# Edge stages of a two-layer graph network: one matmul for the high and low parts, degrees by a matmul of ones, one-hots in one operation

## The edit

The high and low parts lie side by side in one tensor, so that one matmul of 512 columns per tile sums both; the two halves of the result are added by TensorE when it turns the sums over (two accumulating matmuls with an identity in place of a transpose). The column of ones beside the high part goes; in the first layer two matmuls of ones with the selections count the edges, and VectorE reduces and adds the counts. ScalarE makes one chunk of the one-hots, VectorE the other three in a single tensor_tensor. The window sums use one PSUM bank for all pairs, in place of two by turns.

```diff
-HOT_ACT = 2
+HOT_ACT = 1
...
-        m_hi = s.sb("m_hi", [P, 2, GROUP, DIM + 2], F32R)
-        m_lo = s.sb("m_lo", [P, 2, GROUP, DIM], F32R)
+        m_parts = s.sb("m_parts", [P, 2, GROUP, 2, DIM], F32R)
+        m_hi, m_lo = m_parts[:, :, :, 0], m_parts[:, :, :, 1]
...
-        sums = [v[:, 0:DIM + 2] for v in small]
-        sums_t = [v[:, 512 - (DC + 1) * WIN:].rearrange("p (k n) -> p k n", n=WIN) for v in small]
+        sums = small[0]
+        sums_t = small[1][:, 0:(DC + 1) * WIN].rearrange("p (k n) -> p k n", n=WIN)
+        counts = small[1][:, DC * WIN:(DC + GROUP) * WIN]
...
-                    act.copy(sums_sb[:, q // 2], sums[q // 2][0:WIN, :]).then_inc(sums_copied, 1)
+                    act.copy(sums_sb[:], sums[0:WIN, :]).then_inc(sums_copied, 1)
...
-                dve.wait_ge(distances, HOT_ACT * (g + 1))
-
-                for c in range(HOT_ACT, RCHUNKS):
-                    ins = dve.tensor_scalar(hot[:, q % 2, c], typ[q % 2][:], K["type_of"][:, c:c + 1], None,
-                                            ALU.is_equal)
-                ins.then_inc(hot_done, 1)
+
+                dve.wait_ge(hot_act, g + 1)
+                rest = RCHUNKS - HOT_ACT
+                dve.tensor_tensor(hot[:, q % 2, HOT_ACT:], typ[q % 2][:].unsqueeze(1).to_broadcast([P, rest, GROUP * P]),
+                                  K["type_of"][:, HOT_ACT:].unsqueeze(2).to_broadcast([P, rest, GROUP * P]),
+                                  ALU.is_equal).then_inc(hot_done, 1)
...
-                    add(q // 2, acc_at - half_at, acc_at).then_inc(added, 1)
+                    if first:
+                        dve.tensor_reduce(counts_sb[:], counts.rearrange("p (t n) -> p n t", n=WIN), AX_X,
+                                          ALU.add).then_inc(counted, 1)
+                    ins = add(acc_at)
+                    if first:
+                        dve.wait_ge(counted, p + 1)
+                        ins = count(acc_at - half_at, counts_sb[:])
+                    ins.then_inc(added, 1)
...
-                pe.wait_ge(hot_act, g + 1)
...
-                        lhs = sel_at(q, t, P)
-                        pe.matmul(sums[q // 2][:], lhs, m_hi[:, q % 2, t, :], start=(q % 2 == 0 and t == 0), stop=False)
-                        ins = pe.matmul(sums[q // 2][:, 0:DIM], lhs, m_lo[:, q % 2, t, :], start=False,
-                                        stop=(q % 2 == 1 and t == GROUP - 1))
+                        ins = pe.matmul(sums[:], sel_at(q, t, P), m_parts[:, q % 2, t].rearrange("p a d -> p (a d)"),
+                                        start=(q % 2 == 0 and t == 0), stop=(q % 2 == 1 and t == GROUP - 1))
                     if q % 2 == 1:
                         ins.then_inc(summed, 1)
+                    if first and q % 2 == 1:
+
+                        for half in range(2):
+                            pe.matmul(counts, K["ones_r"][:], sel_at(q - 1 + half, 0, GROUP * WIN), start=(half == 0),
+                                      stop=(half == 1))
...
                     for k in range(DC):
-                        ins = pe.transpose(sums_t[q // 2][:, k, :], sums_sb[:, q // 2, k * P:(k + 1) * P],
-                                           K["ident"][0:WIN, 0:WIN])
-                    if first:
-                        ins = pe.transpose(sums_t[q // 2][:, DC, :],
-                                           sums_sb[:, q // 2, DIM:DIM + 1].to_broadcast([WIN, P]),
-                                           K["ident"][0:WIN, 0:WIN])
+
+                        for part in range(2):
+                            ins = pe.matmul(sums_t[:, k, :], sums_sb[:, part * DIM + k * P:part * DIM + (k + 1) * P],
+                                            K["ident"][0:WIN, 0:WIN], start=(part == 0), stop=(part == 1))
```

More of the change, by code:

```diff
@@ L413, in phase_edges @@
         rel_sb = xg[:, RING - RCHUNKS:RING, :]
-        m_hi = s.sb("m_hi", [P, 2, GROUP, DIM + 2], F32R)
-        m_lo = s.sb("m_lo", [P, 2, GROUP, DIM], F32R)
+        m_parts = s.sb("m_parts", [P, 2, GROUP, 2, DIM], F32R)
+        m_hi, m_lo = m_parts[:, :, :, 0], m_parts[:, :, :, 1]
         sel = s.sb("sel", [P, GROUPS_IN_RING, GROUP * WIN + P - WIN], F32R)
-        sums_sb = s.sb("sums_sb", [WIN, 2, DIM + 2])
+        sums_sb = s.sb("sums_sb", [WIN, 2 * DIM])
+        if first:
+            counts_sb = s.sb("counts_sb", [P, WIN])
         shifted = s.sb("shifted", [P, GROUP])
@@ L454, in phase_edges @@
         if first:
+            counted = s.sem("counted")
             columns_out = s.sem("columns_out")
@@ L546, in _ @@
             dve.memset(sel[:].bitcast(F32), 0.0).then_inc(filled, 1)
-            dve.memset(m_hi[:, :, :, DIM:].bitcast(F32), 0.0).then_inc(filled, 1)
-            dve.wait_ge(filled, 2)
-            dve.memset(m_hi[:, :, :, DIM:DIM + 1].bitcast(F32), 1.0).then_inc(filled, 1)
             dve.wait_ge(rel_in, 48)
@@ L585, in select, with add, count @@
                                          dst.unsqueeze(2).to_broadcast([P, GROUP, WIN]), ALU.is_equal)
-            def add(b, base, acc_at):
+            def add(acc_at):
                 part = K["acc"][:, ds(acc_at, WIN), :]
-                ins = dve.tensor_tensor(part, part, sums_t[b][:, 0:DC, :].rearrange("p k n -> p n k"), ALU.add)
-                if first:
-                    part = K["deg"][:, ds(base, WIN)]
-                    ins = dve.tensor_tensor(part, part, sums_t[b][:, DC, :], ALU.add)
-                return ins
+                return dve.tensor_tensor(part, part, sums_t[:, 0:DC, :].rearrange("p k n -> p n k"), ALU.add)
+            def count(base, found):
+                part = K["deg"][:, ds(base, WIN)]
+                return dve.tensor_tensor(part, part, found, ALU.add)
             def short():
@@ L644, in all_windows @@
                         dve.wait_ge(win_summed, g * WINDOWS + w + 1)
-                        add(0, w * WIN, half_at + w * WIN).then_inc(win_added, 1)
+                        ins = add(half_at + w * WIN)
+                        if first:
+                            ins = count(w * WIN, sums_t[:, DC, :])
+                        ins.then_inc(win_added, 1)
                 over_groups(dve, (0, pick_row), (2, message), (2, low), (0, one_hot), (3, all_windows), rolled=True)
@@ L658, in _ @@
             pe.wait_ge(rel_split, 3)
-            pe.wait_ge(filled, 3)
+            pe.wait_ge(filled, 1)
             def spread_types(g, q, i):
@@ L718, in sum_window @@
                             for t in range(GROUP):
-                                ins = pe.matmul(sums_t[0][:, k, :], part[:, q % 2, t, k * P:(k + 1) * P],
+                                ins = pe.matmul(sums_t[:, k, :], part[:, q % 2, t, k * P:(k + 1) * P],
                                                 sel_at(q, t, WIN), start=(part is m_hi and t == 0),
@@ L723, in sum_window @@
                         for t in range(GROUP):
-                            ins = pe.matmul(sums_t[0][:, DC, :], K["ones_r"][:], sel_at(q, t, WIN),
+                            ins = pe.matmul(sums_t[:, DC, :], K["ones_r"][:], sel_at(q, t, WIN),
                                             start=(t == 0), stop=(t == GROUP - 1))
```

## The computation

```python
def _mgcn_conv(x, edge_index, edge_type, rel, W_in, W_out, W_loop, b, n):
    src, dst = (edge_index[0], edge_index[1])
    e = edge_index.shape[1]
    half = e // 2
    m = x[src] * rel[edge_type]
    m = jnp.concatenate([m[:half] @ W_in, m[half:] @ W_out], 0)
    deg = jax.ops.segment_sum(jnp.ones((e,), x.dtype), dst, num_segments=n)
    norm = 1.0 / jnp.maximum(deg, 1.0)
    agg = jax.ops.segment_sum(m * norm[dst][:, None], dst, num_segments=n)
    return jnp.tanh(agg + x @ W_loop + b)
```

## Where the time went without the edit

| | us |
|---|---|
| median of 3 runs (range) | 3228.06 (3227.19 to 3231.78) |
| the profiled execution, its own time | 3233.05 |
| its span | 3231.3 |
| TensorE busy, share | 2762.4, 85% |
| VectorE busy, share | 2315.1, 72% |
| ScalarE busy, share | 1866.6, 58% |
| GpSimd busy, share | 1909.9, 59% |
| granted TensorE clock, mean | 0.962 of full speed |

### Its profile

One profiled execution on the slowest core, in us unless ns is written; L12 is line 12 of the kernel. 1 busy time (PEld: TensorE's weight loads), 2 busy tenths in 40 slices (PEclk: granted clock), 3 DMA queues, 4 the chain that ended last, 5 costly groups with the idle time before them and its releaser, 6 DMA issues. The chain is left out here.

```text
span 3231.3 us, 55511 instructions
## 1 busy us (share of the span) xinstructions
PE 2762.4 (85%) x20722; PEld 2588.2 (80%) x20722; DVE 2315.1 (72%) x3335; ACT 1866.6 (58%) x3175; POOL 1909.9 (59%) x2002
## 2 busy tenths in 40 slices
PE   4888888888889888797888888888888886887998
PEld 3887888888788888696787887878877776877998
DVE  6776777777777777886777777777777775885666
ACT  5556655555555555585555555555555553775443
POOL 4666666666666666356666666666666663762232
PEclk9999999999999999898999999999999997998999
DMA  7433333333233333343333333333333332442222
GB/s 241 129 89 89 90 89 90 90 89 91 88 90 89 90 89 90 98 156 97 90 89 90 89 90 89 90 90 91 89 90 89 91 89 77 146 131 90 70 68 65
DMA packets 163099, 313.24 MB, mean 97 GB/s; under 512 B 34062, under 2 KB 95950, under 8 KB 162870
## 3 DMA queue, kind: packets, MB, share of 16 engines
q0 software_dynamic: 79872, 218.21, 23.2%
q1 hardware_dynamic: 80832, 89.69, 8.6%
q10 hardware_dynamic: 2165, 2.26, 0.2%
HBM read 264.16 MB, written 45.88 MB: 96 GB/s over the span
## 5 line engine op out<-in xcount | busy, mean ns | idle before, releaser
L678 PE MATMUL edge_rg<-edge_rel_hi,edge_hot 128*128 128x256 f32 x6656 | 1547.2, 292 | 87.6 <-issue 74.4
L678 PE MATMUL edge_rg<-edge_rel_lo,edge_hot 128*128 128x256 f32 x4992 | 1308.7, 288 | 52.1 <-issue 50.6
L678 PEld LDWEIGHTS edge_rg<-edge_rel_hi,edge_hot 128*128 128x128 f32 x6656 | 1215.9, 196 | 137.5 <-issue 96.4
L507 ACT ACTIVATE edge_hot<-edge_typ,minus_type 128x512 fp32r<-128x512 f32 x832 | 526.8, 685 | 942.3 <-DMA dense_prev<-emb_t 374.0
L483 POOL DMA_INDIRECT edge_xg<-h,src x832 | 800.4, 962 | 440.5 <-issue 208.3
L483 POOL DMA_INDIRECT edge_xg<-emb,src x832 | 798.1, 959 | 439.5 <-issue 205.5
L678 PEld LDWEIGHTS edge_rg<-edge_rel_lo,edge_hot 128*128 128x128 f32 x4992 | 980.1, 196 | 71.3 <-issue 70.3
L573 DVE TENSOR_TENSOR edge_rg<-edge_xg,edge_rg 128x1024 f32<-128x1024 f32 x416 | 510.3, 1227 | 421.8 <-remote 379.2
L579 DVE TENSOR_TENSOR edge_m_lo<-edge_rg,edge_m_hi 128x1024 fp32r<-128x1024 f32 x416 | 509.4, 1225 | 242.5 <-ACT edge_m_hi L500 133.6
L564 DVE TENSOR_SCALAR edge_hot<-edge_typ,type_of 128x512 fp32r<-128x512 f32 x832 | 582.6, 742 | 8.3 <-ACT edge_hot L507 8.3
L691 PE MATMUL edge_small<-edge_m_hi,edge_sel 128*128 128x258 f32 x1664 | 459.3, 307 | 104.8 <-DVE edge_m_lo L579 99.6
(11 more groups left out here) (176 smaller groups left out, 3716.4 us busy)
## 6 DMA issues: line engine op xcount, KB each, us to landing
edge_xg<-emb,src POOLq DMA_INDIRECT x832
edge_xg<-h,src POOLq DMA_INDIRECT x832
set_x_rows<-in_x SPq DMA_DIRECT2D x25, 256.0 KB, 3.3
emb<-set_e_rows SPq DMA_DIRECT2D x25, 256.0 KB, 2.8
emb_t<-acc SPq DMA_DIRECT2D x5, 1280.0 KB
dense_prev<-emb_t SPq DMA_DIRECT2D x25, 256.0 KB, 2.7
h_t<-dense_work SPq DMA_DIRECT2D x25, 256.0 KB, 2.0
h<-dense_work SPq DMA_DIRECT2D x25, 256.0 KB, 2.1
```

Of the source, the lines that this page charges most:

```text
L507: act.activation(hot[:, q % 2, c], typ[q % 2][:], ACT.Abs, bias=K["minus_type"][:, c:c + 1]).then_inc(distances, 1)
L678: ins = pe.matmul(rg[q % 2][:, t, :], hot[:, q % 2, c, t * P:(t + 1) * P], part[:, c, :], start=(c == 0 and part is rel_hi), stop=(c == FULL))
```

## On the chip

New time over old: 1.0013, so close to no change.

The changed kernel takes 3235.47 us (median of 40 runs, 3229.73 to 3242.05), the kernel before 3231.22 us (40 runs): a ratio of 1.0013, with a 95% interval from 1.0008 to 1.0018. That is 4 us in 3231, no difference that matters, and it stands against large shifts of work between the engines.

A forecast was written before the change was run, and what follows sets the result against it. The prediction took TensorE as the nearer bound in the edge stages; after VectorE's idle absorbed most added work, net about 0.1 us a group over 416 groups made 40 us more, giving 3266 us, range 3190 to 3345.

The forecast's parts named there:

- VectorE's one-hots cost 0.35 us a group more: VectorE, edge stages: two 512-element operations, 1.40 us together, become one of 1,536 elements, 1.75 us: 0.35 us more a group.
- VectorE's idle absorbs most of this, but not behind a stall, where TensorE waits for VectorE; net 0.1 us a group, 40 us slower: VectorE before its message operation: 1.0 us of idle a group absorbs most added work; 0.1 us over 416 groups remains.
- TensorE is the nearer bound: Edge stages, 5.9 us a group: TensorE is nearer to binding; VectorE idles 1.0 us a group waiting for relation rows.
- Four window matmuls of 512 columns take as long as eight of 256: TensorE's window sums: four matmuls 0.23 us apart, 0.92 us, against eight 0.12 us apart, 0.96 us: 0.04 us less.
- The turn-over: TensorE, per pair: four plain matmuls replace two or three transposes, 0.1 to 0.2 us a group more; first-layer counts add 0.14.
- ScalarE gained: ScalarE, edge stages: the change frees 1.1 us a group, but ScalarE was idle.
- Fewer TensorE instructions might thin out the stalls: TensorE: eight of some 75 instructions fewer a group may cut 1.1 us of gaps and stalls by at most 8%, 0.09 us.
- faster: Whole kernel: stalls follow TensorE's instruction count and the high part comes earlier; 0.15 us a group less, 3165 us; chance 0.28.

## Afterwards

### Why the prediction was wrong

The prediction was 3266 us, 40 more than before; measured were 4 more, 3235.47 against 3231.22. That 3235 lies inside the range of 3190 to 3345 is no credit to the sum, whose 40 us did not appear.

The main cause: in the edge stages the kernel waits for TensorE's semaphore updates (the signals that its results are there), which come late while GpSimd gathers rows; it does not run at the pace of VectorE's, ScalarE's or TensorE's work. With the gathers replaced by plain transfers of the same size from SyncE, the rest as it was, the kernel before fell from 3232 to 2768 us, and ScalarE, which in it started on average 2.05 us after the end of the matmul that it waited for, started 0.04 us after it. So what the change adds to VectorE or takes from ScalarE fits into waiting time, and the total stays. With plain transfers, where VectorE has no such waits, the change costs 145.5 us, 5.3%. That the gathers cost this time is measured; that they cost it by way of the late updates is read from the traces, where the two come and go together.

- *VectorE's one-hots cost 0.35 us a group more.* Right to the hundredth: 1.75 us against 1.40. With plain transfers this is nearly the whole price of the change: 0.34 us in each of 416 groups is 141 of its 145.5 us.
- *VectorE's idle absorbs most of this, but not behind a stall, where TensorE waits for VectorE; net 0.1 us a group, 40 us slower.* This is the step that failed: the 0.1 us that the idle was not to absorb measured 0.01 (4 us in 416 groups). The idle absorbed nearly all of it. The one-hot part put alone into the kernel before left the time at 0.9986 of it, and in the change VectorE's busy time in the two edge stages (between 80 and 1295 us and between 1460 and 2680 us) rose from 1761 to 1935 us, 174 more, and its idle time there fell from 674 to 500, while these stages stayed as long as they were.
- *TensorE is the nearer bound.* Wrong. Four relation-row matmuls a group left out of the change, 200 us of TensorE at 0.12 us each, gave some 15 to 20 us. VectorE's idle of 1.0 us a group was rightly read as waiting for the relation rows, but not as waiting for their matmuls: where it waited, its message operation started on average 2.70 us after the last of them had ended. Waits of up to 3.12 us with the releaser "remote" (the profile found no work whose end fits), in an operation that waits for TensorE, stood in the rows, and were priced as idle time without asking what ended them.
- *Four window matmuls of 512 columns take as long as eight of 256.* Right: they start 0.23 us apart. The turn-over was sized too small, at 0.1 to 0.2 us a group: from its start to the next window matmul it takes 0.81 us a pair where it was 0.17, so 0.3 us a group more. ScalarE gained 0.97 us a group, where 1.1 was forecast. None of it showed in the total.
- *Fewer TensorE instructions might thin out the stalls.* The chance given to faster rested on that. The updates are indeed less late in the change (ScalarE's first operation starts 1.32 us after its matmul's end where it was 2.05), but the group still costs 5.9 us; with four more matmuls and their loads a group left out, the time moved some 0.5%. The size of this term was also miscounted: 8 of 75 instructions are 11%, not 8%, so at most 0.12 us and not 0.09; and 3228 + 40 is 3268, not 3266.

What stays open: whether it is GpSimd's issuing of the gathers or their scattered rows that holds the updates up (the plain transfers changed both, and the engine that issues them), by what path, and what makes just 5.9 us of it. TensorE also pauses among the relation-row matmuls of a group while the gathers run, 128 us in all in the kernel before and never with plain transfers; the runs do not separate these pauses from the late updates. GpSimd is not itself saturated: four gathers issued 1.25 us apart are 5.0 us a group, it also waits for TensorE's updates, and its rows lie ready 7.5 us before they are used. But these 5.0 us would bind if the updates alone came on time. By that estimate prompt updates are worth some 0.9 us a group of the 1.17 that the plain transfers gave the kernel before (5.93 to 4.76), and the change would cost 0.1 us a group there (5.10 against 5.0) and not 0.34. The 0.9% that the change without its one-hot part lost is not explained either.

### What to carry to other kernels

When operations on several engines start at the same instant after a wait whose releaser is "remote" or a transfer of another stage, set the semaphore's update beside the end of the work that makes it. If the update is late, trimming that work or its readers may give nothing until what delays the update is gone: here 0.5 us a group less on TensorE left the time within 0.5% of the kernel before, and as much less on VectorE within 0.2%. Before trading work between engines, ask what the kernel costs with the suspected disturbance removed: here the same change reads as 0.1% with gathers and 5.3% without.

The Trainium skill's page "DMA: Bandwidth & Descriptors", section "SWDGE vs HWDGE vs iDMA", says that plain transfers belong on SyncE or ScalarE, whose descriptors are made by hardware, and irregular ones on GpSimd, which makes them in software. Here the issuer and the pattern, changed together, went with 464 us of 3232, though GpSimd had nothing else to do in these stages; how the descriptors are made no run here shows.

### What the runs showed of the hardware

While GpSimd issued indirect gathers, TensorE's semaphore updates came late in every kernel, by over 4 us in a tenth of the turns of the kernel before (ScalarE's first operation after the type matmul, where it waited: median 1.74 us, nine in ten within 4.23 us), and at once, 0.01 us after the matmuls' ends, in the other stages and in both kernels without gathers. Waits for other engines in the same stretches ended on time: in the kernel after, all 370 waits of ScalarE's rounding for VectorE's message and all 273 of VectorE's low part for that rounding ended 0.03 us after the work waited for. Held-up updates are let go together: at 643.9 us of the kernel before, three updates for matmuls that ended between 640.7 and 641.1 arrived within 0.1 us. TensorE runs on meanwhile for some microseconds, and then stops without a wait of its own (the idle 0.40 us named "issue" at 643.82, among the matmuls of one group, between which the program has no wait). In the kernel before it did so 288 times, 128 us in all, in the change 116 times, 55 us, and with plain transfers never.
